# The second maximum of tile b moves from the end of a pair to behind the next pair's first maximum of tile a

### What does this kernel compute?

```python
h = _L0_tok_ref(x, ...)                         # 5-tap projection, relu, batch statistics -> (8, 746, 128)
h = h + _L0_attn_ref(_layernorm(h), ...)        # full attention, one head of 128
h = h + _L0_ffn_ref(_layernorm(h), ...)         # the part below

# in _L0_ffn_ref, 8 heads of 16 channels, TOPK = 16, scale = 128 ** -0.5:
x = x + depthwise_conv3(x)
q, k, v = split_heads(x @ qkv_w.T + qkv_b)
logits = jnp.einsum('bmd,bpd->bmp', q * scale, k)        # 746 x 746 for each batch and head
_, idx = lax.top_k(logits, 16)
attn = softmax(q * scale . k[idx])                       # over the 16 chosen keys only
out = attn . v[idx]
return heads_joined(out) @ wo_w.T + wo_b
```

### Which lines change?

`second_eight` gets the number of its tile as an argument. The one for tile b is no longer issued at the end of its own pair, behind `late_ops`, but in the next period, behind that period's `first_eight(0)` and ahead of `early_ops`. The last one of the program is issued in the period behind the last pair. The order on VectorE goes from first a, (early), replace a, first b, second a, replace b, (late), second b to first a, second b of the pair before, (early), replace a, first b, second a, replace b, (late). The other engines' programs are unchanged.

```diff
--- before.py
+++ after.py
@@ -1057,6 +1057,7 @@
 
 
                 i, n = steps(b, j, 0)
+                earlier = steps(*before[0:2], 0)[1] if before is not None else None
 
                 def first_eight(s):
                     dve.wait_ge(s_sc, n + s + 1)
@@ -1072,7 +1073,7 @@
                     apart(nc.vector.match_replace(halves(rest[:, s, :]), top_a[:, s, :], pair[s][:, :, 0:H2], -3.0e38)
                           ).then_inc(s_rest, 1)
 
-                def second_eight(s):
+                def second_eight(s, n):
                     dve.wait_ge(s_rest, n + s + 1)
                     if n:
                         dve.wait_ge(s_pen, n + s - 1)
@@ -1080,6 +1081,8 @@
 
                 if i is not None:
                     first_eight(0)
+                if earlier is not None:
+                    second_eight(1, earlier)
                 if front is not None:
                     early_ops(place(j), front)
                 if b >= 0 and j == (54 if b == B - 1 else 56):
@@ -1089,13 +1092,10 @@
                 if i is not None:
                     without_them(0)
                     first_eight(1)
-                    second_eight(0)
+                    second_eight(0, n)
                     without_them(1)
                 if front is not None:
                     late_ops(place(j), front)
-                if i is not None:
-                    second_eight(1)
-
             periods(period)
```

### Where does the old version spend its time?

The page is one execution under the profiler, slowest core; times in us unless marked ns, Lnnn a source line. Parts: engine busy times, 40 slices in busy tenths (PEclk is TensorE's granted clock), DMA queues, the critical chain, the costliest instruction groups (busy, mean ns, idle before and its releaser), DMA issues. The chain is left out here.

```text
span 1288.6 us, 35691 instructions
## 1 busy us (share of the span) xinstructions
PE 1150.5 (89%) x13425; PEld 859.3 (67%) x13425; DVE 1108.9 (86%) x1854; ACT 994.1 (77%) x2061; POOL 338.4 (26%) x742
## 2 busy tenths in 40 slices
PE   7956599989999999999999999999999999888895
PEld 4635366767677766777677767766677767666664
DVE  1112299999999999999999999999999999999993
ACT  2135388888889888888888888988888888866774
POOL 1023412251214412351225221441235122311001
PEclk9979699999999999999999999999999999989998
DMA  3100100010001100010001100110001000110000
GB/s 85 37 0 1 55 11 20 21 56 20 17 15 57 32 21 20 25 49 27 20 20 57 32 17 14 57 32 20 21 23 50 27 20 20 57 32 18 19 15 25
DMA packets 36769, 37.58 MB, mean 29 GB/s; under 512 B 5048, under 2 KB 36472, under 8 KB 36600
## 3 DMA queue, kind: packets, MB, share of 16 engines
q1 hardware_dynamic: 36600, 35.31, 8.7%
HBM read 22.80 MB, written 12.49 MB: 27 GB/s over the span
## 5 line engine op out<-in xcount | busy, mean ns | idle before, releaser
L610 PE MATMUL pair<-stack 98*128 98x128 bf16 (+1 forms) x3072 | 464.5, 247 | 28.9 <-ACT pen L938 24.6
L938 ACT ACTIVATE pen<-pair,top_b 128x746 bf16<-128x746 f32 x384 | 340.1, 886 | 126.1 <-DVE top_b L1079 116.9
L610 PEld LDWEIGHTS pair<-stack 98*128 98x128 bf16 (+1 forms) x3072 | 271.4, 98 | 223.2 <-ACT pen L938 92.8
L1066 DVE MAX8 top_a<-pair 128x8 f32<-128x746 f32 x384 | 357.2, 930 | 20.4 <-PE pair L610 20.1
L1079 DVE MAX8 top_b<-rest 128x8 f32<-128x746 f32 x384 | 356.6, 929 | 10.4 <-issue 1.0
L929 ACT ACTIVATE wT<-pair 128x384 f32<-128x384 f32 x768 | 335.9, 496 | 36.0 <-PE pair L610 35.2
L1072 DVE MATCH_REPLACE8 rest<-top_a,pair 128x746 f32<-128x746 f32 x384 | 355.0, 924 | 0.3 <-issue 0.3
L610 PE MATMUL pair<-neg_big,pen 128*128 128x128 bf16 x2304 | 309.4, 220 | 0.0
L610 PEld LDWEIGHTS pair<-neg_big,pen 128*128 128x128 bf16 x2304 | 225.7, 98 | 2.5
L583 POOL CAST shift<-top_a 128x2 bf16<-128x2 f32 x192 | 37.3, 194 | 649.9 <-DVE top_a L1066 509.1
L610 PE MATMUL pair<-W_cols,wo_cols 128*128 128x128 f32 x984 | 156.6, 288 | 7.7 <-ACT qf L904 3.7
(11 more groups left out here) (116 smaller groups left out, 1224.4 us busy)
## 6 DMA issues: line engine op xcount, KB each, us to landing
qk_parts<-parts SPq DMA_DIRECT2D x48, 192.0 KB, 2.0
stack<-qk_parts SPq DMA_DIRECT2D x128, 72.0 KB
stack<-qk_parts SPq DMA_DIRECT2D x128, 48.0 KB
stack<-qk_parts SPq DMA_DIRECT2D x128, 24.0 KB
x_sb<-in_x_dram SPq DMA_DIRECT2D x8, 375.0 KB
out_dram<-res SPq DMA_DIRECT2D x8, 320.0 KB
out_dram<-res SPq DMA_DIRECT2D x8, 53.0 KB
W_rows<-in_L_tok_W_dram SPq DMA_DIRECT2D x1, 320.0 KB, 2.9
```

What stands on the lines that cost most here:

```text
L610: return nc.tensor.matmul(o, lhsT=l, rhs=r, start=start, stop=stop, skip_group_check=True)
L938: nc.scalar.activation(halves(pen[:, s, 0:N]), pair[s][:, :, 0:H2], ACT.Relu, bias=top_b[:, s, 7:8], scale=-1.0).then_inc(s_pen, 1)
L1066: apart(nc.vector.max(top_a[:, s, :], pair[s][:, :, 0:H2])).then_inc(s_ta, 1)
```

### How long did it take before?

| | |
|---|---|
| time, median (lowest to highest) | 1290.8 us (1290.01 to 1291.59) |
| the profiled execution, its span | 1290.31 us, 1288.6 us |
| PE busy | 1150.5 us, 89% |
| DVE busy | 1108.9 us, 86% |
| ACT busy | 994.1 us, 77% |
| POOL busy | 338.4 us, 26% |
| mean granted TensorE clock | 0.979 of full speed |
| DVE, idle before the first maxima (L1066) | 20.4 us |
| ACT, idle before the penalties (L938) | 126.1 us |

### Faster or slower?

The edit cost 20.3% of the run time.

The changed kernel takes 1552.8 us (1550.4 to 1555.1) against 1290.8: a ratio of 1.203, 95% interval 1.199 to 1.207. The two second maxima at the ends of the program stand at 159.6 and 1527.9 us instead of at 158.6 and 1267.0, so all of the loss, 260 us, lies in the 192 pairs: 7.13 us per pair instead of 5.77.

A forecast was written before the change was run, and what follows sets the result against it. VectorE was taken to bound the kernel; uncovered loops add 1.13 us to each of 192 pairs, 217 us, giving 1508, plus 10 to 30 us for tile a's later penalty: forecast 1522 us, range 1475 to 1580.

The forecast's parts named there:

- What bounds it: Steady part: VectorE bounds the kernel with six 746-wide operations per pair, 5.77 us, about 20 us idle before first maxima.
- The loop and its length: Second maximum, ScalarE penalty, TensorE score products, next first maximum of the same buffer: about 2.6 us, only 1.75 us covered.
- Small operations fall into the holes: VectorE stands still some 0.85 us twice per pair; statistics and the attention maximum fall there and cost nothing.
- The sum: A pair takes 0.85 + 2.6 + 0.85 + 2.6 = 6.9 us, 1.13 more; over 192 pairs 217 us, giving 1508.
- ScalarE's order: Both penalties run in program order with exponentials and copies; tile a's penalty comes later, 10 to 30 us in all.
- a possible addition without a price: A lower TensorE clock in the new holes could add more time; no size given.
- The gain: VectorE: dependent operations no longer back to back, 1.01 against 0.85 us; at best 0.3 us per pair, 60 us.
- The strongest counter-case: Penalty and products fit behind one VectorE operation, 0.3 us per pair won, about 1235 us; chance of faster 0.04.

### Why was the prediction right, and where its sum fell short?

The forecast was 1522 us in a range of 1475 to 1580, and the changed kernel took 1552.8. The main cause of the 262 us: the second maximum of tile b and of tile a each release a chain over ScalarE and TensorE back to VectorE's next first maximum of the same buffer. That chain takes 2.53 us on average for tile b, where no other work stands in it. The order before lets two other VectorE operations run meanwhile for either tile, the new order one, and VectorE's idle time before the first maxima went from 20.4 to 298.1 us. A smaller part, about 30 us by the estimate below, is TensorE's lower clock.

- *What bounds it.* The prediction said that VectorE sets the pace with six operations and hardly any idle time. Right: VectorE had 20.4 us of idle time before the first maxima, at 5.79 us per pair, and was busy for 1081.3 of the 1108.4 us between the first and the last second maximum. TensorE was close behind with 1032.4.
- *The loop and its length.* It put second maximum, penalty, score products, first maximum at 2.6 us, covered by 1.75 us. Measured in the kernel after: 2.53 us on average for tile b, and in one pair 0.96, 0.94 and 0.68 us for its three steps. The idle time before the first maxima rose by 278 us where the time rose by 262. With the cover of tile a alone shortened, in the old order otherwise, the kernel took 1467 us. With the score products freed from the penalty and the order on ScalarE and TensorE changed as well, the new and the old order took 1350.4 and 1351.1 us, 6.07 and 6.10 us per pair: but for what can hide under the 0.3 us per pair by which both are slower than the kernel before, the order costs only through these chains.
- *Small operations fall into the holes.* Right where seen: the attention maximum stands in the gap of tile b and the first maximum follows the products at once.
- *The sum.* It gave 6.9 us per pair, 1508 us; measured 7.15. The term that was too small is what delays tile a: 10 to 30 us, put on ScalarE's order, where 0.38 us per pair, 73 us, were measured between its 2.91 us and the 2.53 of tile b. ScalarE was hardly late: the penalty of tile a starts 0.98 us behind its second maximum against 0.95 for tile b, some 5 us in all. The score products of tile a start 1.35 us behind the penalty's start instead of 0.95, for two reasons. First, in TensorE's program they stand behind the matrix products of the next batch. Second, in some pairs that work ran at the lower clock, which the prediction had named as a possible addition without a price. Where no stretch of the lower clock touches it, the distance of tile a is 2.70 us, which leaves 0.17 us per pair, about 33 us, to the queue. With the score products issued ahead of the next batch's, the kernel took 1490.8 us, 62 us less: the distance fell to 2.53 us where the clock was full, and the time at 1.2 GHz fell from 96 to 48 us.
- *Luck in the sum.* In the 165 pairs of the kernel after that the lower clock does not touch, a pair takes 6.92 us, the 6.9 of the sum. Its two loops were put at 2.6 us each and measure 2.51 and 2.70 there, so two small misses cancel.

One pair shows both reasons. This is tile a in the kernel after, at the place in a batch where the distance is longest, in two batches that follow each other. The program is the same at both places. In the first the granted clock is 1.00 throughout:

```profile
502.72 0.92 DVE L1080 MAX8 top_b<-rest 128x8 f32<-128x746 f32 x1
...
503.68 0.94 ACT L938 ACTIVATE pen<-pair,top_b 128x746 bf16<-128x746 f32 x1
...
504.46 0.85 PE L610 MATMUL pair<-xnT,Wk_sb 128*128 128x373 f32 x2
...
505.77 0.54 PE L610 MATMUL pair<-stack 96*128 96x373 bf16 x3
...
506.35 0.94 DVE L1067 MAX8 top_a<-pair 128x8 f32<-128x746 f32 x1 [1.80 <-issue]
```

In the second it is not:

```profile
673.72 0.92 DVE L1080 MAX8 top_b<-rest 128x8 f32<-128x746 f32 x1
...
674.13 2.22 PE L610 MATMUL pair<-W_cols,wo_cols 128*128 128x128 f32 x10 [0.53 <-ACT kT L878]
...
674.67 0.94 ACT L938 ACTIVATE pen<-pair,top_b 128x746 bf16<-128x746 f32 x1
...
676.35 1.56 PE L610 MATMUL pair<-xnT,Wk_sb 128*128 128x373 f32 x2
...
678.42 0.54 PE L610 MATMUL pair<-stack 96*128 96x373 bf16 x3
...
679.00 0.94 DVE L1067 MAX8 top_a<-pair 128x8 f32<-128x746 f32 x1 [3.46 <-issue]
```

The busy times of a stretch in the middle of it (span, PE, PEld, DVE, ACT and POOL busy, granted clock, DMA share, GB/s):

```profile
674.50:677.90 3.40, 3.40 (x15) 2.82 (x14) 1.04 (x3) 1.49 (x3) 0.00 (x0) 0.50 0.17 52
```

From second to first maximum it is 3.63 us in the first and 5.28 us in the second. In both, the score products stand behind ten products of `wo_cols` and `W_cols` that the kernel's `warm` issues as filler (shown at 674.13), behind the row for the shift, and behind the products for the keys (504.46, 676.35) and queries of the attention. In the second the granted clock was 0.50, the level of 1.2 GHz, from 674.5 to 677.9, and the products for the keys took 1.56 us instead of 0.85. In the 12 us from 660, in which TensorE was busy for 9.06 us, the clock had been 1.00.

Comparing every such pair with the same place in other batches gives the clock's share of the 262 us as an estimate: about 30 us in the first seven batches; the eighth has no counterpart. Over the whole run the mean granted clock fell from 0.979 to 0.954, while TensorE's busy share fell from 89 to 76%, and the time at 1.2 GHz in the part with the pairs rose from 7 to 96 us.

- *What the prediction did not see.* It named one loop. There is a second one that alone costs as much. With the buffer wait of the scores taken away and nothing else, the kernel still took 1560 us, 7.20 us per pair: the exponentials of tile a stand behind penalty b on ScalarE, the masks of tile b wait for them, and all of TensorE's later work, the next scores a among it, stands behind the masks; TensorE idled 321 us there. The same edit in the old order changed nothing (1291.1 us). This changes no number of the forecast, whose loop is seen step by step in the trace, but cutting only the forecast's loop won nothing. The Trainium skill, in "PSUM — Partial Sum Buffer", section "Engine vs sequencer instructions", says that the queues of ScalarE and VectorE are strictly first in, first out and that TensorE's matmuls start in program order; by that rule a late operation holds back everything behind its waiter, needed or not, and the traces agree: in one pair of that run ScalarE stood 1.36 us for the second maximum of tile b, with exponentials next in its program that did not need it and whose masks had ended 1.20 us before ScalarE went on.
- *The gain.* Up to 0.3 us per pair was expected from parting dependent operations on VectorE. It cannot be seen in the result, since VectorE was no longer the bottleneck. With both chains cut, the two orders took the same time too, at 6.07 and 6.10 us per pair, where VectorE again had idle time (81.1 and 54.3 us before the first maxima). No run had VectorE setting the pace in the new order, so the gain remains untested.
- *The strongest counter-case*, that penalty and products fit behind one operation, fell: 2.53 us against 1.75 us of cover.

What stays open: the exact share of the lower clock, for which there is the estimate above and no run, and how much either chain alone would cost if the other were free. No run frees the second chain and leaves the first.

### What carries over to other kernels?

Where an engine works on two buffers in turn and another engine has to hand each back, write down for every buffer how much of the engine's own work lies between releasing it and needing it again, and compare that with the length of the hand-back chain in the trace. Moving one operation of six changed this cover for both buffers (from two operations to one), though only one buffer's operation was moved: the cover of tile a shrank because the moved operation had been part of it. And a wait cut in one place can be worth nothing, as the 1560 us show, until the program order of the other engines is checked for a second path from the same late operation.

### What did the runs show of the hardware?

- ScalarE's penalty of 128x746 values took 918 ns reading `rest` in SBUF and 884 ns reading the scores in PSUM (medians of 384 each), the same function and the same output; the scores lie in two halves in PSUM and in one piece in `rest`, so place and layout are not told apart.
- VectorE's replacement started 0.90 us after an unrelated maximum and 1.10 us after the maximum whose result it reads; in the counts of busy time both are 0.92 us long.
- Two products of 128x373 f32 values for the keys of the attention took 0.85 us together where the granted clock was 1.00, and 1.56 us in the stretch where it was 0.50 (1.2 GHz).
